# Attention pair, second layer: block values weighted on GpSimd (POOL) instead of VectorE (DVE), with POOL's stacks and biases issued in pieces

**Profiler page.** How to read it: one execution, slowest core, us unless ns; L and a number is a source line. 1 busy time by engine, 2 the same in 40 slices (tenths; PEclk the granted TensorE clock), 3 DMA queues, 4 the chain that set the end, 5 groups by cost and what they waited for, 6 DMA issues and landing times.

```text
span 4094.2 us, 80429 instructions
## 1 busy us (share of the span) xinstructions
PE 3912.5 (96%) x25681; PEld 1450.7 (35%) x25681; DVE 3265.9 (80%) x6288; ACT 2789.5 (68%) x3626; POOL 1951.2 (48%) x909
## 2 busy tenths in 40 slices
PE   3999999999999999999999999999999999999999
PEld 2223443234422444224432244323443234422444
DVE  3777887778877798778877788777887779877788
ACT  2366676766766677666777667676776667767677
POOL 3597106951089410993029910498105961079410
PEclk7799999999999999999999999999999999999999
DMA  1001000010000100000000000000000010000100
GB/s 34 1 1 32 1 1 11 1 32 1 1 12 4 30 1 11 1 11 22 1 12 1 11 22 1 11 1 22 12 1 12 1 32 1 1 11 1 32 1 11
DMA packets 15052, 41.75 MB, mean 10 GB/s; under 512 B 4068, under 2 KB 4068, under 8 KB 12260
## 3 DMA queue, kind: packets, MB, share of 16 engines
q1 hardware_dynamic: 14692, 36.96, 3.0%
HBM read 20.17 MB, written 8.39 MB: 7 GB/s over the span
## 4 chain that ended last, share of the span: by engine, by line
PE 84%; DVE 8%; issue 5%; ACT 2%; DVEq 0%; SPq 0%; POOL 0%; DMA 0%; ACTq 0%; POOLq 0%
PE sum_banks L478 24%; PE score_banks L564 20%; PE sum_banks L576 20%; PE score_banks L464 12%; PE sum_banks L500 3%; PE sum_banks L436 2%; DVE tile_max L915 2%; DVE e_whole L1082 1%; DVE part_scr L1058 1%; DVE c_stack L942 1%; ACT g_tr L732 1%; PE score_banks L428 1%; PE sum_banks L413 1%; DVE k_low L962 1%; DVE x_abs L896 0%
## 5 line engine op out<-in xcount | busy, mean ns | idle before, releaser
L915 DVE TENSOR_REDUCE tile_max<-sum_banks 128x1 f32<-128x512 f32 (+1 forms) x2128 | 1363.9, 685 | 446.4 <-PE sum_banks L436 443.9
L353 POOL TENSOR_TENSOR e_sum<-e_sum,e_whole 128x1024 f32<-128x1024 f32 x704 | 1659.5, 2357 | 85.3 <-ACT e_whole L750 34.2
L750 ACT ACTIVATE e_whole<-score_banks,no_bias,down 128x1024 f32<-128x1024 f32 x1024 | 1228.8, 1204 | 530.4 <-PE score_banks L464 515.7
L812 ACT ACTIVATE e_whole<-e_whole,exp_bias 128x1024 f32<-128x1024 f32 x1024 | 1176.1, 1149 | 518.4 <-DVE e_whole L1082 500.8
L1082 DVE TENSOR_SCALAR_CACHE_REDUCE e_whole<-score_banks,neg_down 128x1024 f32<-128x1024 f32 x1024 | 1292.8, 1281 | 132.0 <-PE score_banks L564 122.3
L478 PE MATMUL sum_banks<-e_whole,proj 128*64 128x512 f32 x4096 | 1125.2, 627 | 0.0
L576 PE MATMUL sum_banks<-e_whole,v_scaled 128*64 128x512 f32 x4096 | 1056.1, 596 | 40.9 <-DVE v_scaled L1071 29.7
L564 PE MATMUL score_banks<-k_high,q_split 128*64 128x512 f16 x4096 | 806.1, 382 | 15.8 <-DMA k_low<-k_low 8.0
L564 PE MATMUL score_banks<-k_low,q_split 128*64 128x512 f16 x4096 | 804.6, 381 | 0.0
L436 PE MATMUL sum_banks<-f_tr,g_tr 33*128 33x512 f16 x2128 | 696.6, 400 | 25.1 <-DVE tile_max L915 19.8
L350 POOL TENSOR_TENSOR e_sum<-e_whole 128x1024 f32<-128x1024 f32 x32 | 75.5, 2359 | 1271.8 <-ACT e_whole L750 1271.8
(11 more groups left out here) (146 smaller groups left out, 1757.6 us busy)
## 6 DMA issues: line engine op xcount, KB each, us to landing
x_in<-in_x_dram SPq DMA_DIRECT2D x19, 1024.0 KB, 4.9
out_dram<-x_mid SPq DMA_DIRECT2D x32, 256.0 KB, 2.7
k_high<-k_high SPq DMA_DIRECT2D x32, 128.0 KB, 2.2
k_low<-k_low SPq DMA_DIRECT2D x32, 128.0 KB, 2.2
w<-in_L_conv_wg_dram SPq DMA_DIRECT2D x2, 2.0 KB
w<-in_L_conv_wf_dram SPq DMA_DIRECT2D x2, 2.0 KB
w<-in_L_conv_wh_dram SPq DMA_DIRECT2D x2, 16.0 KB
b<-in_L_conv_bh_dram SPq DMA_DIRECT2D x1, 32.0 KB
```

The lines of the kernel that those rows point to most:

```text
L353: nc.gpsimd.tensor_tensor(acc, acc, e_whole[:, i % U0, :], ALU.add).then_inc(e_added, 1)
L750: nc.scalar.activation(e_whole[:, i % U0, :].rearrange("p (a n) -> p a n", a=2), score_banks[:, 2 * (i % 2):2 * (i % 2) + 2, :], ACT.Exp, ...
L812: nc.scalar.activation(e_whole[:, u, :], e_whole[:, u, :], ACT.Exp, bias=exp_bias[:, u:u + 1], scale=-1.0, accum_out=part_sum[:, u // NCH, ...
L915: nc.vector.reduce_max(tile_max[:, blk, j:j + 1], sum_banks[:, (2 + j % banks) % 4, :], AX_X).then_inc(a_used, 1)
```

**Starting point.**

- time, median of 3 runs: 4099.08 us (4093.83 to 4103.65)
- profiled execution, own time: 4096.22 us
- its span: 4094.2 us
- PE busy: 3912.5 us (96%)
- DVE busy: 3265.9 us (80%)
- ACT busy: 2789.5 us (68%)
- POOL busy: 1951.2 us (48%)
- chain that ended last: PE 84%, DVE 8%, issue 5%, ACT 2%

**Computes.**

```python
def layer0(x, wf, bf, wg, bg, wh, bh, gamma):      # x: (8, 4096, 64)
    f, g, hh = x @ wf + bf, x @ wg + bg, x @ wh + bh    # 8, 8 and 64 channels
    attn = softmax(einsum('bnk,bmk->bnm', g, f))
    return gamma * einsum('bnm,bmc->bnc', attn, hh) + x

def layer1(x, Wq, bq, Wk, bk, Wv, bv, gamma):
    q, k, v = x @ Wq + bq, x @ Wk + bk, x @ Wv + bv     # 64 channels each
    attn = softmax(einsum('bic,bjc->bij', q, k))
    return gamma * einsum('bmn,bnc->bmc', attn, v) + x
```

**Change tried.** POOL does the multiplication of a block's values with its weights; DVE only signals that the weights are there (`norm_ready`). POOL's other work of the second layer stands between these multiplications: the second half of the bias of v in 2 pieces, the reduction over partitions behind block 2, the eight stack operations behind blocks 6 to 13, and the bias of the first layer's values, one operation of 128x2048 before, in eight pieces of 128x256 behind blocks 14 to 21. Blocks 22 to 31 go in a loop of two. The waits of DVE for the biased values and for a free slot of `v_scaled` go to POOL as well.

```diff
+    BV_PARTS, TOP_AT, STACK_AT, SPREAD = 2, 2, 6, 22
@@ gpsimd
-            def bias_h(image, par):
-                pool.wait_ge(pj_act, (image + 1) * RT)
-                h = proj[:, par, :, GFW:PW]
-                nc.gpsimd.tensor_tensor(h, h, b0[:, GFW:PW].unsqueeze(1).to_broadcast([P, T, C]), ALU.add
-                                        ).then_inc(h_biased, 1)
+            def bias_h(par, first, n):
+                h = proj[:, par, first:first + n, GFW:PW]
+                return nc.gpsimd.tensor_tensor(h, h, b0[:, GFW:PW].unsqueeze(1).to_broadcast([P, n, C]), ALU.add)
+
+            def weigh_values(image, i, slot):
+                pool.wait_ge(norm_ready, image * T + i + 1)
+                pool.wait_ge(pv1_done, image * NCH * T + i * NCH + FREE_E1 - NCH)
+                nc.gpsimd.tensor_tensor(v_scaled[:, slot, :, :],
+                                        v1[:, i, :].unsqueeze(1).to_broadcast([P, NCH, C]),
+                                        norm_w[:, slot, :].unsqueeze(2).to_broadcast([P, NCH, C]), ALU.mult
+                                        ).then_inc(v_scaled_ready, 1)
+
+            def second_layer(image, par):
+                ahead = image + 2
+                pool.wait_ge(v1_sb, 2 * image + 1)
+                bias_v(0, T // 2)
+                for i in range(SPREAD):
+                    pool.wait_ge(v1_biased, (1 + BV_PARTS) * image + max(1, min(i + 1, 1 + BV_PARTS)))
+                    weigh_values(image, i, i % 2)
+                    if i < BV_PARTS:
+                        pool.wait_ge(v1_sb, 2 * image + 2)
+                        n = T // 2 // BV_PARTS
+                        bias_v(T // 2 + i * n, n)
+                    if i == TOP_AT:
+                        top_of_all(ahead)
+                    part = i - STACK_AT
+                    if part == 0:
+                        pool.wait_ge(high_ready, ahead + 1)
+                        pool.wait_ge(unit_ps, ahead * UNITS)
+                    if part == 4:
+                        pool.wait_ge(low_ready, ahead + 1)
+                    if 0 <= part < 8:
+                        if part % 4 < 2:
+                            stack_f(part // 4, part % 2)
+                        else:
+                            stack_g(part // 4, part % 2)
+                    if part == 8:
+                        pool.wait_ge(pj_act, (ahead + 1) * RT)
+                    if 8 <= part < 16:
+                        last = bias_h(par, (part - 8) * (T // 8), T // 8)
+                        if part == 15:
+                            last.then_inc(h_biased, 1)
+                with pool.Fori(SPREAD // 2, T // 2) as two_blocks:
+                    for odd in range(2):
+                        weigh_values(image, two_blocks * 2 + odd, odd)
@@ gpsimd, main loop
                     residual(two * 2 + par, NCH - 1)
-                    bias_v(two * 2 + par, 0)
-                    bias_v(two * 2 + par, 1)
-                    stack(two * 2 + par + 2)
-                    bias_h(two * 2 + par + 2, par)
+                    second_layer(two * 2 + par, par)
@@ vector, weigh_chunks and weigh_values
-                    chain.count(nc.vector.tensor_scalar(norm_w[:, par, :], chunk_w[:, par, :], inv_sum1[:, par:par + 1],
-                                                       None, ALU.mult))
-
-                def weigh_values(i, par):
-                    chain.wait()
-                    dve.wait_ge(v1_biased, 2 * image + (1 if isinstance(i, int) and i < T // 2 else 2))
-                    dve.wait_ge(pv1_done, image * NCH * T + i * NCH + FREE_E1 - NCH)
-                    nc.vector.tensor_tensor(v_scaled[:, par, :, :],
-                                            v1[:, i, :].unsqueeze(1).to_broadcast([P, NCH, C]),
-                                            norm_w[:, par, :].unsqueeze(2).to_broadcast([P, NCH, C]), ALU.mult
-                                            ).then_inc(v_scaled_ready, 1)
+                    nc.vector.tensor_scalar(norm_w[:, par, :], chunk_w[:, par, :], inv_sum1[:, par:par + 1],
+                                            None, ALU.mult).then_inc(norm_ready, 1)
```

More of the change, by code:

```diff
@@ L190, in attention_pair_kernel @@
         e_added = sem("e_added")
-        v_scaled_ready = sem("v_scaled_ready")
+        v_scaled_ready, norm_ready = sem("v_scaled_ready"), sem("norm_ready")
         o_act, o_dve, o_ps = sem("o_act"), sem("o_dve"), sem("o_ps")
@@ L309, in _, with top_of_all @@
             pool.wait_ge(h_weighted, 2)
-            def stack(image, after_units=True):
+            def top_of_all(image):
                 pool.wait_ge(fg_abs_ready, image + 1)
@@ L315, in stack, with stack_f @@
                                                bass.bass_isa.ReduceOp.max).then_inc(fg_top_ready, 1)
-                one = ones_h[:, :].unsqueeze(2).unsqueeze(3).to_broadcast([P, T, 2, CK])
-                for half, (part, ready) in enumerate(((fg_high, high_ready), (fg_low, low_ready))):
+            one = ones_h[:, :].unsqueeze(2).unsqueeze(3).to_broadcast([P, T, 2, CK])
+            def stack_f(half, second):
+                src = (fg_high, fg_low)[half][:, :, 1, :].unsqueeze(2).to_broadcast([P, T, 2, CK])
+                col = 2 * CK * half + HIGH * second
+                dst = f_stack[:, :, col:col + 2 * CK].rearrange("p t (r c) -> p t r c", r=2)
+                nc.gpsimd.tensor_tensor(dst, src, one, ALU.mult).then_inc(f_stacked, 1)
@@ new lines, in stack_g, with stack @@
+            def stack_g(half, second):
+                src = (fg_high, fg_low)[half][:, :, 0, :].unsqueeze(2).to_broadcast([P, T, 2, CK])
+                col = HIGH * second
+                dst = g_stack[:, :, col:col + KS].rearrange("p t (r a c) -> p t r a c", r=2, a=2)[:, :, :, half, :]
+                nc.gpsimd.tensor_tensor(dst, src, one, ALU.mult).then_inc(g_stacked, 1)
+            def stack(image):
+                top_of_all(image)
+                for half, ready in enumerate((high_ready, low_ready)):
@@ L318, in stack @@
                     pool.wait_ge(ready, image + 1)
-                    if after_units and half == 0:
+                    if image > 0 and half == 0:
                         pool.wait_ge(unit_ps, image * UNITS)
[L321 to L328, removed]
-            def bias_h(image, par):
-                pool.wait_ge(pj_act, (image + 1) * RT)
-                h = proj[:, par, :, GFW:PW]
-                nc.gpsimd.tensor_tensor(h, h, b0[:, GFW:PW].unsqueeze(1).to_broadcast([P, T, C]), ALU.add
-                                        ).then_inc(h_biased, 1)
@@ L336, in bias_v @@
[L336 to L339, removed]
-                                        ).then_inc(v1_biased, 1)
+                    for second in range(2):
+                        stack_f(half, second)
+                    for second in range(2):
+                        stack_g(half, second)
@@ new lines, in bias_h, with bias_v @@
+            def bias_h(par, first, n):
+                h = proj[:, par, first:first + n, GFW:PW]
+                return nc.gpsimd.tensor_tensor(h, h, b0[:, GFW:PW].unsqueeze(1).to_broadcast([P, n, C]), ALU.add)
+            def bias_v(first, n):
+                v = v1[:, first:first + n, :]
+                nc.gpsimd.tensor_tensor(v, v, b1v[:, :].unsqueeze(1).to_broadcast([P, n, C]), ALU.add
+                                        ).then_inc(v1_biased, 1)
+            def weigh_values(image, i, slot):
[5 more added lines that the diff above has]
+                                        ).then_inc(v_scaled_ready, 1)
@@ L362, in _ @@
             for par in range(2):
-                stack(par, par == 1)
-                bias_h(par, par)
+                stack(par)
+                pool.wait_ge(pj_act, (par + 1) * RT)
+                bias_h(par, 0, T).then_inc(h_biased, 1)
             with pool.Fori(0, B // 2) as two:
@@ L882, in _ @@
             LINK_PIECES, LINK_MAX, LINK_ATT = 7, 2, 1
-            LINK_BOUND, LINK_W = SCANS + 4, 3
+            LINK_BOUND, LINK_W = SCANS + 4, 2
             LINK_BLOCK = LINK_W
@@ L1109, in steps1 @@
                                 weigh_chunks(t * 2 + odd - 1, 1 - odd)
-                                weigh_values(t * 2 + odd - 1, 1 - odd)
                 steps1(0, True)
@@ L1122, in image_steps @@
                 weigh_chunks(T - 1, 1)
-                weigh_values(T - 1, 1)
                 scales(image + 2, par, score_banks[:, 0, :])
```

**Effect.** New time over old: 1.0086, so slower.

| | before | after |
|---|---|---|
| time, median | 4096.85 us (4093.83 to 4103.65, 4 runs) | 4130.26 us (4128.89 to 4134.21, 4 runs) |
| ratio to before | | 1.0086, 95% interval 1.0074 to 1.0099 |
| span of the profiled execution | 4094.2 us | 4132.1 us |

The account below looks back on a forecast made before the run. The prediction took PE (TensorE) to set the pace in the steady second layer. From 4099 us it subtracted 39 for the bias stall and added 5 for image edges, giving 4065 us, range 4050 to 4083.

Parts of the forecast that it names:

- TensorE sets the pace in the steady part: Steady second layer: PE busy 20.00 of 20 us with 142 matmuls at full clock, DVE busy 17.63 us.
- DVE's relief: Steady second layer: the 0.42 us of DVE removed per block is mostly off the path and worth little.
- the stall against the long bias: Once per image, POOL's 4.55 us bias holds up DVE and PE; pieces remove it, 4.9 us an image, 39 in eight.
- the hand-over: Steady blocks: POOL's multiplication takes 0.6 us against 0.42, passing to another engine perhaps 0.3 more; the margin absorbs this.
- a margin of 0.7: Between values ready at 2102.44 and PE's use of them at 2103.17: 0.7 us to absorb the slower multiplication.
- the edges of an image: First blocks and last block of an image: PE waits for values at once, about 0.6 us an image, 5 in all.
- the stack pieces as a risk: Second layer: a stack piece might delay DVE's small chain, an alternative cause within the 4132 us slower case.
- Its way to slower: POOL answers later than assumed, overrunning the margin by 0.3 us in some 240 blocks: 4132 us; chance of slower 0.05.

**Why the prediction was wrong.**

**The main cause.** POOL's program of the second layer has a reduction over partitions of a 128x2 array between the multiplications of blocks 2 and 3. Its row in the profile is 0.37 us long, but it keeps POOL from other work for 13.6 us (1916.61 to 1930.18 in image 3; 12.9 to 14.2 over the eight), and the blocks are 6.9 us apart. POOL starts block 3's multiplication 7.4 us after its weights are there, TensorE idles 6.55 us, and it then runs at 0.50 of its clock (1.2 GHz) for some 6 us more. The block takes 15.2 to 16.5 us where 6.9 is normal: 8.8 us an image, 70 us in eight. With the reduction left out (a copy of 128x2 in its place), and nothing else changed, the kernel took 4058.0 us against 4130.3; with block 3's multiplication alone given back to DVE and the reduction in place, 4058.5. In both the long block is gone in all eight images.

**Right: TensorE sets the pace in the steady part, and DVE's relief is worth nothing there.** DVE lost 116 us of busy time. With the pieces kept and all the multiplications back on DVE the kernel took 4054.4 us, with them on POOL and no reduction 4058.0, and the second layer took 218.4 and 218.2 us.

**Right in kind, a little low in size: the stall against the long bias.** In the kernel before, POOL's bias of 128x2048 ran for 4.55 us and a small DVE operation on SBUF beside it lasted 4.14 us, to its end. The forecast said that this stall would go with the bias in pieces, and gave it 4.9 us an image, read from missing matmuls. With the bias in pieces and the reduction left out the layer shrank from 223.9 to 218.2 us, 5.7 us an image and some 45 in eight, with all of POOL's operations of that stretch counted (the stacks stretched DVE's multiplication to 1.22 us once per image as well). In the whole kernel the pieces with all multiplications on DVE were worth 38 us (4092.8 to 4054.4), where the forecast had 39. The images were not quite alike, as the forecast took them to be: the stretched operation lasted 3.2 us in four of them and 4.1 to 4.2 in the other four. The Trainium skill, SBUF — State Buffer, section Who interferes with whom, has DVE and GpSimd share a pair of ports under an exclusive lock that is held for the whole instruction. The trace agrees: DVE's operation ended when POOL's did. Whether cutting the bias alone would do, without placing each piece behind a multiplication, was not tried.

**Right: the hand-over fits its margin.** The forecast gave POOL's multiplication 0.6 us and the hand-over perhaps 0.3 more, inside a margin of 0.7. POOL's multiplication took 612 ns against DVE's 425, began 0.1 us after the weights, and in steady blocks nobody waits for it. The forecast added 5 us for the edges of an image. PE's wait there is visible at the last block (0.41 us in image 3 after, 0.31 before), 0.1 us an image more, so this term was too large rather than too small.

**Wrong: the list of what stands in POOL's program between two multiplications.** The forecast moved a task with a deadline every 6.9 us onto POOL, priced the multiplication and the bias pieces, named the stack pieces as a risk, and did not mention the reduction, which so stood at nothing in its sum. Its sum of -39 and +5 us lacked a term of about +70. Its way to slower named a hand-over late by 0.3 us in each of some 240 blocks, 4132 us: near the measured time by accident, with another mechanism, and one that the trace contradicts in every steady block.

The trace before the change held the warning. In the start-up of the kernel before, the timeline of POOL reads as follows, with the DVE operation that makes the stack's input:

```profile
56.00 4.55 POOL L333 TENSOR_TENSOR proj<-proj,b 128x2048 f32<-128x2048 f32 x1
66.49 0.37 POOL L314 PARTITION_ALL_REDUCE fg_top<-fg_abs  x1 [5.94 <-issue]
68.53 0.43 DVE L1000 CAST fg_high<-proj 128x512 f16<-128x512 f32 x1
74.23 2.03 POOL L324 TENSOR_TENSOR f_stack<-fg_high,ones_h 128x512 f16<-128x512 f16 x2 [7.37 <-issue]
```

From 60.55 to 74.23 is 13.7 us, as long as in the middle of the kernel after, with "issue" on both sides. The 5.94 ahead are the reduction's own: its input had been complete since 48.17. Behind it the stack had to wait for DVE until 68.96; the 5.3 us from there to 74.23 have no cause that the profile shows. In the second layer of the kernel before the same reduction stood in front of some 28 us of leisure (its next row on POOL started at 1936.48), where 7 us behind it can't be seen. The Trainium skill, GPSIMD Engine Reference, section Instruction dispatch, says that the first call to freshly loaded GpSimd code pays a load of about 6 us without an instruction that the profile shows. The 5.7 to 6.5 us ahead of the reduction's row (eight images of the kernel after) agree with it; the 6.7 to 7.8 behind it, ahead of a multiplication whose inputs are there, are as long again, so this case pays on the way back too. That it is code being loaded is the page's account; the runs here show the two gaps and what they cost, not their contents.

**What stays open.** Of the 38 us between the two profiled spans (4094.2 and 4132.1), 25 are inside the second layer (70 lost at block 3, 45 gained at the bias). Some 14 lie between an image's last block and the next image's first, where TensorE's clock falls to 0.50 as the first layer begins, after a gap of about 2 us in its work. The windows of the first layer's begin, image 4, before and then after (us, busy and instructions of PE, PEld, DVE, ACT and POOL, then PEclk):

```profile
2126.00:2130.00 4.00, 4.00 (x13) 0.68 (x12) 2.05 (x4) 1.77 (x2) 3.81 (x2) 0.50 0.00 0
2130.00:2134.00 4.00, 4.00 (x22) 0.87 (x24) 2.58 (x4) 2.48 (x3) 3.62 (x2) 0.93 0.00 0
```
```profile
2146.00:2150.00 4.00, 4.00 (x12) 0.43 (x8) 1.74 (x3) 1.99 (x2) 2.85 (x3) 0.50 0.00 0
2150.00:2154.00 4.00, 4.00 (x18) 0.63 (x16) 1.29 (x2) 1.20 (x1) 2.16 (x1) 0.50 0.00 0
```

Before, the slow stretch ends some 10 us after it began (2120 to 2130); after, some 17 (2138 to 2155). It varies from image to image in every kernel. The share of the clock that is missing in a passage, summed, comes to 6.3 us before and 8.3 after, 2.0 more, which is as much as the passage is longer (269.4 to 271.3). In the kernel without the reduction and the two with one or all multiplications back on DVE it is 7.3 to 7.8 us, and the passages took 269.8 to 270.7. What sets the length of the slow stretch was not isolated.

**What to carry to other kernels.**

Before a task with a deadline is given to an engine, list everything else that engine's program does between two deadlines, and take each operation's price from the end of the one before to the start of the one after, at a place where its inputs and those of the next have long been ready; the row's own duration can be a small part (here 0.37 of 13.6 us). A cost that hides in an engine's leisure appears when the leisure is filled, and the saving on the relieved engine is nothing if that engine didn't set the pace. And where one engine's long operation holds up another's short ones, cutting it and spreading the pieces over the blocks can win back the stall: here 5.5 us an image in the layer and 38 us of 4093 in the whole, with the multiplications left on DVE. How much of that is the cutting and how much the place of the pieces was not separated.

**What the runs showed of the hardware that was not expected.**

- A GpSimd reduction over partitions of 128x2 elements between two multiplications occupies GpSimd for 12.9 to 14.2 us (eight images): about 6 us ahead of its row, 0.37 in it, about 7 behind it. At start-up the part ahead was 5.94 us.
- A 6.55 us gap of TensorE lengthened its block by 9.6 us (16.5 against 6.9): after it the granted clock was 0.50 (1.2 GHz) for about 6 us of work. In the kernel before, the four gaps of 2.9 us (images 2, 3, 6, 7) were followed by a slow stretch of 3.4 us in three cases and by none in image 2 (granted clock 1.00 from 1454 to 1462); of the four gaps of 2.0 us, three were followed by one.
- GpSimd multiplied 128x256 f32 elements with both operands broadcast in 612 ns, 1.44 times DVE's 425, and answered DVE's semaphore about 0.1 us after the end of the operation that raised it.
